# Tokeniser weights loaded third, every engine's stages in another order, the rope sum made in PSUM, and guesses squared on ScalarE

**Trace summary.** One profiled execution on the slowest core, in us unless ns is written; L12 is line 12 of the kernel. 1 busy time (PEld: TensorE's weight loads), 2 busy tenths in 40 slices (PEclk: granted clock), 3 DMA queues, 4 the chain that ended last, 5 costly groups with the idle time before them and its releaser, 6 DMA issues.

```text
span 123.0 us, 1827 instructions; the slowest of 8 cores (118.0 to 123.0 us)
## 1 busy us (share of the span) xinstructions
PE 96.4 (78%) x550; PEld 64.8 (53%) x550; DVE 91.6 (74%) x267; ACT 63.1 (51%) x155; POOL 46.5 (38%) x60
## 2 busy tenths in 40 slices
PE   0089308992796499999479997847999989989897
PEld 0033308861362264648237674524777768588883
DVE  0278299959869983789685779999619899999831
ACT  4573520153544977896494289665751625525020
POOL 6000831950604325570906130422212665854500
PEclk9999955899769999999975699995579999999999
DMA  2979899100000000000000000000000000001111
GB/s 64 240 231 223 204 326 326 58 0 10 4 12 5 0 3 0 0 0 0 0 5 0 3 0 0 0 0 8 0 0 0 0 0 0 3 3 42 39 38 38
DMA packets 5050, 5.79 MB, mean 47 GB/s; under 512 B 608, under 2 KB 4256, under 8 KB 5040
## 3 DMA queue, kind: packets, MB, share of 16 engines
q1 hardware_dynamic: 5040, 5.68, 16.8%
HBM read 5.14 MB, written 0.46 MB: 46 GB/s over the span
## 4 chain that ended last, share of the span: by engine, by line
DVE 35%; PE 34%; POOL 9%; ACT 8%; issue 8%; DMA 3%; SPq 0%; DVEq 0%; POOLq 0%; ACTq 0%
PE bank L1024 11%; PE bank L1058 6%; PE bank_a L1024 4%; DVE wf L653 3%; DMA px<-in_patches 3%; PE bank L1101 3%; DVE wgu_lo L664 2%; DVE wf L658 2%; ACT pt L956 2%; POOL wn L393 2%; POOL rope_s L420 2%; POOL wn L398 2%; PE bank L1134 2%; POOL rope_c L406 2%; DVE fh_lo L817 2%
## 5 line engine op out<-in xcount | busy, mean ns | idle before, releaser
L1058 PE MATMUL bank<-idle 128*128 128x512 bf16 x48 | 14.0, 445 | 6.6 <-DVE idle L455 6.6
L398 POOL TENSOR_TENSOR wn<-wf,w_scale 128x512 f32<-128x512 f32 (+2 forms) x8 | 9.1, 1140 | 22.3 <-DVE wf L658 22.3
L393 POOL TENSOR_TENSOR wn<-wf,w_inv 128x512 f32<-128x512 f32 (+2 forms) x8 | 8.5, 1084 | 13.7 <-DVE w_inv L649 13.7
L1058 PEld LDWEIGHTS bank<-idle 128*128 128x128 bf16 x48 | 5.2, 111 | 12.9 <-DVE idle L455 6.6
L1024 PE MATMUL bank<-wgu_hi,fx_hi 128*113 128x512 f32 (+1 forms) x24 | 10.3, 431 | 0.4 <-DVE fx_lo L771 0.4
L1101 PE MATMUL bank<-wqk_sb,x_t 128*113 128x512 f32 x16 | 9.0, 693 | 1.8 <-DVE rope_n L687 1.2
L1024 PE MATMUL bank<-wgu_lo,fx_hi 128*113 128x512 f32 (+1 forms) x24 | 10.0, 415 | 0.0
L1024 PE MATMUL bank<-wgu_hi,fx_lo 128*113 128x512 f32 (+1 forms) x24 | 9.8, 410 | 0.0
L907 ACT ACTIVATE wa<-wn 128x512 bf16<-128x512 f32 (+2 forms) x8 | 5.0, 632 | 8.5 <-POOL wn L393 8.5
L956 ACT ACTIVATE pt<-bank 113x904 f32<-113x904 f32 x8 | 7.0, 920 | 3.5 <-PE bank L1134 3.5
L440 POOL TENSOR_TENSOR h_quot<-h_hid,hb_inv 113x704 f32<-113x704 f32 (+2 forms) x5 | 6.7, 1331 | 4.1 <-DVE hb_inv L798 2.8
(11 more groups left out here) (179 smaller groups left out, 265.5 us busy)
## 6 DMA issues: line engine op xcount, KB each, us to landing
wf<-in_wgu SPq DMA_DIRECT2D x1, 768.0 KB, 12.1
wp_sb<-in_wp SPq DMA_DIRECT2D x2, 384.0 KB, 10.8
wf<-in_wdown SPq DMA_DIRECT2D x1, 704.0 KB, 6.6
wf<-in_wgu SPq DMA_DIRECT2D x1, 640.0 KB, 10.2
wqk_sb<-in_wqk_t SPq DMA_DIRECT2D x1, 512.0 KB, 7.4
out<-res SPq DMA_DIRECT2D x4, 112.0 KB
px<-in_patches SPq DMA_DIRECT2D x2, 216.0 KB
hx<-in_txt SPq DMA_DIRECT2D x4, 77.0 KB
```

The source lines that it names most:

```text
L393: pool.tensor_tensor(blocks(wn[:, pieces[n]], BLK), blocks(wf[:, pieces[n]], BLK), spread(w_inv[:, piece_blocks(n)], BLK), ALU.mult).then_ ...
L398: pool.tensor_tensor(blocks(wn[:, pieces[n]], BLK), blocks(wf[:, pieces[n]], BLK), spread(w_scale[:, piece_blocks(n)], BLK), ALU.mult).the ...
L1058: pe.matmul(warm_ps, idle_16[:, 0:P], idle_16[:], start=True, stop=True)
```

**Old kernel.**

| | before |
|---|---|
| median of 3 runs | 124.26 us (124.18 to 124.35) |
| the profiled execution | 124.73 us |
| span of its slowest core (core 7) | 123.0 us |
| PE busy | 96.4 us (78%) |
| DVE busy | 91.6 us (74%) |
| ACT busy | 63.1 us (51%) |
| POOL busy | 46.5 us (38%) |
| chain that ended last | DVE 35%, PE 34%, POOL 9%, ACT 8%, issue 8%, DMA 3% |

**Computes.**

```python
def tok(x):                        # 36 image patches of 768 values per sequence
    y = layernorm(patches(x)) * ln1_g + ln1_b
    y = y @ Wp + bp                # Wp: 768 x 256
    return layernorm(y) * ln2_g + ln2_b

def attn(x):                       # differential attention, 16 half heads of 16 values
    q, k = rmsnorm(x @ Wq.T), rmsnorm(x @ Wk.T)
    q, k = rope(q), rope(k)        # x*cos + swapped x*sin
    p = softmax(causal(q @ k.T / sqrt(hd)))
    o = (p[:, 0] - lam * p[:, 1]) @ v
    return (layernorm(o) * (1 - LAMBDA_INIT)) @ Wproj.T

def ffn(x):                        # every operand rounded to FP4 in blocks of 16
    h = silu(fp4_linear(x, w_gate)) * fp4_linear(x, w_up)
    return fp4_linear(h, w_down)

h = concat(tok(x), txt)            # 36 + 77 = 113 rows, 256 columns
h = h + attn(layernorm(h))
h = h + ffn(layernorm(h))
```

**Modification.** The order of the loads changes: patches, columns and the tokeniser weights come first, the feed-forward weights later. The lists of all five engines are put in another order. The rope sum on VectorE goes: TensorE transposes the cosine product and the sine product into the same PSUM tile, the second accumulating on the first. ScalarE squares each guess, and VectorE makes the product of variance and square in one instruction where it took two (an add of epsilon, or a first product, went before). The same is done for the normalisations of the patches, the tokens, the heads and the feed-forward input. The tables of semaphores and tiles follow. Of the re-ordered lists, the starts of three are shown.

```diff
-            def ln_epsilon(s):
+            def ln_check(s):
                 dve.wait_ge(on.ln_aggr, s + 1)
-                dve.tensor_scalar(in_eps[s][0:T], in_mean[s][0:T, 1:2], LN_EPS, None, ALU.add).then_inc(on.ln_eps_added, 1)
-
-            def ln_check(s):
-                dve.wait_ge(on.ln_eps_added, s + 1)
-                dve.wait_ge(on.ln_guessed, s + 1)
-                dve.tensor_scalar(in_check[s][0:T], in_eps[s][0:T], in_guess[s][0:T], in_guess[s][0:T],
-                                  ALU.mult, ALU.mult).then_inc(on.ln_checked, 1)
+                dve.wait_ge(on.ln_gsquared, s + 1)
+                dve.tensor_scalar(in_check[s][0:T], in_mean[s][0:T, 1:2], LN_EPS, in_square[s][0:T],
+                                  ALU.add, ALU.mult).then_inc(on.ln_checked, 1)
 
             def ln_root(s):
                 dve.wait_ge(on.ln_checked, s + 1)
                 newton(dve, in_rstd[s][0:T], in_check[s][0:T], in_guess[s][0:T]).then_inc(on.ln_rooted, 1)
...
-                dve.wait_ge(on.qk_guessed, s + 1)
-                dve.tensor_tensor(qm_half[s][0:T], qk_var[s][0:T], qm_guess[s][0:T], ALU.mult).then_inc(on.qk_checked, 1)
-
-            def qk_check_again(s):
-                dve.wait_ge(on.qk_checked, 2 * s + 1)
-                dve.tensor_tensor(qm_check[s][0:T], qm_half[s][0:T], qm_guess[s][0:T], ALU.mult).then_inc(on.qk_checked, 1)
+                dve.wait_ge(on.qk_gsquared, s + 1)
+                dve.tensor_tensor(qm_check[s][0:T], qk_var[s][0:T], qm_square[s][0:T], ALU.mult).then_inc(on.qk_checked, 1)
 
             def qk_root(s):
-                dve.wait_ge(on.qk_checked, 2 * s + 2)
+                dve.wait_ge(on.qk_checked, s + 1)
                 newton(dve, qm_rstd[s][0:T], qm_check[s][0:T], qm_guess[s][0:T]).then_inc(on.qk_rooted, 1)
...
-            def rope_sum(s):
-                dve.wait_ge(on.qk_cos, s + 1)
-                dve.wait_ge(on.qk_sin, 2 * s + 2)
-                after(dve, on.qkt_made, s - 1)
-                dve.tensor_tensor(qkr[s % 2][0:T, :], qkc[s % 2][0:T, :], qks[s % 2][0:T, :], ALU.add).then_inc(on.qk_roped, 1)
...
+            def ln_square_guess(s):
+                act.wait_ge(on.ln_guessed, s + 1)
+                act.activation(in_square[s][0:T], in_guess[s][0:T], ACT.Square).then_inc(on.ln_gsquared, 1)
...
             def qk_turn(s):
-                pe.wait_ge(on.qk_roped, s + 1)
+                pe.wait_ge(on.qk_cos, s + 1)
+                pe.wait_ge(on.qk_sin, 2 * s + 2)
                 for c in range(2 * KD):
-                    mm = pe.transpose(qkt_ps[:, c, :], qkr[s % 2][0:T, c * P:(c + 1) * P], ident[0:T, 0:T])
+                    for part, first in ((qkc, True), (qks, False)):
+                        mm = pe.matmul(qkt_ps[:, c, :], part[s % 2][0:T, c * P:(c + 1) * P], ident[0:T, 0:T],
+                                       is_transpose=True, start=first, stop=not first)
...
         def sync_program(sp, s):
-            s.load_patches(1); s.load_patches(0); s.load_down(); s.load_lambdas(); s.load_values(); s.load_columns()
-            s.load_basis(); s.load_gate_up(0); s.load_text(1); s.load_text(2); s.load_tokeniser(1)
-            s.load_tokeniser(0); s.load_text(0); s.load_gate_up(1); s.load_projection(); s.load_rows(); s.load_text(3)
-            s.load_qk(); s.place_tokens(0); s.place_tokens(1); s.store(0); s.store(1); s.store(2); s.store(3)
+            s.load_patches(0); s.load_patches(1); s.load_columns(); s.load_tokeniser(1); s.load_tokeniser(0)
+            s.load_down(); s.load_basis(); s.load_text(0); s.load_text(3); s.load_text(2); s.load_rows()
+            s.load_text(1); s.load_projection(); s.load_values(); s.load_lambdas(); s.load_qk(); s.load_gate_up(0)
+            s.place_tokens(0); s.load_gate_up(1); s.place_tokens(1); s.store(0); s.store(1); s.store(2); s.store(3)
...
-            s.patch_sums(); s.fixed_columns(); s.patch_moments(); s.patch_epsilon(0); s.patch_check(0)
-            s.patch_epsilon(1); s.w_maxima(0); s.patch_root(0); s.patch_bias(0); s.w_maxima(1); s.w_scales(0)
-            s.patch_check(1); s.patch_root(1); s.w_inverse(0); s.patch_gain(0); s.patch_bias(1); s.w_round(0)
...
+            s.patch_sums(); s.fixed_columns(); s.patch_moments(); s.patch_check(0); s.patch_root(0); s.patch_bias(0)
+            s.patch_check(1); s.patch_root(1); s.patch_bias(1); s.patch_gain(0); s.patch_gain(1); s.w_maxima(0)
+            s.w_maxima(1); s.w_scales(0); s.token_bias(); s.w_inverse(0); s.token_copy(); s.token_sums(0)
+            s.token_sums(1); s.token_moments(0); s.token_moments(1); s.token_gain(0); s.token_gain(1)
+            s.token_check(0); s.token_root(0); s.token_shift(0); s.token_check(1); s.ln_sums(0); s.token_shift_all(0)
+            s.ln_moments(0); s.w_round(0); s.token_root(1); s.ln_check(0); s.ln_root(0); s.ln_bias(0)
+            s.token_shift_all(1); s.w_round(1); s.token_shift(1); s.w_codes(0); s.w_codes(1); s.ln_sums(1)
+            s.ln_sums(2); s.ln_moments(1); s.ln_moments(2); s.qk_sums(0); s.w_maxima(2); s.ln_check(1); s.ln_check(2)
...
-            s.constants(); s.w_quotients(0); s.w_quotients(1); s.w_dequantise(0); s.w_dequantise(1); s.w_quotients(2)
-            s.w_quotients(3); s.w_quotients(4); s.w_quotients(5); s.w_quotients(6); s.sines(0); s.cosines(0)
-            s.cosines(1); s.sines(1); s.w_dequantise(2); s.w_quotients(7); s.sines(2); s.cosines(2); s.w_dequantise(3)
...
+            s.constants(); s.w_quotients(0); s.w_quotients(1); s.w_dequantise(0); s.w_dequantise(1); s.sines(0)
+            s.cosines(0); s.w_quotients(2); s.w_quotients(3); s.sines(1); s.cosines(1); s.w_quotients(4)
+            s.w_quotients(5); s.sines(2); s.cosines(2); s.w_quotients(6); s.sines(3); s.cosines(3); s.w_dequantise(2)
```

More of the change, by code:

```diff
@@ L171, in early_fusion @@
         in_mean, out_mean = each("in_mean", [P, 2]), each("out_mean", [P, 2])
[L172 to L175, removed]
+        in_shift, in_log, in_guess, in_square, in_check, in_rstd = (
+            each(f"in_{n}", [P, 1]) for n in ("shift", "log", "guess", "square", "check", "rstd"))
+        out_shift, res_log, res_guess, res_square, res_check, res_rstd = (
+            each(f"res_{n}", [P, 1]) for n in ("shift", "log", "guess", "square", "check", "rstd"))
         xn, x_t = pair("xn", [P, D]), pair("x_t", [P, KD, T])
         sq = sb("sq", [P, 2 * SH, HD + 1])
-        qk_var, qm_log, qm_guess, qm_half, qm_check, qm_rstd = (
-            each(f"qk_{n}", [P, 2 * SH]) for n in ("var", "log", "guess", "half", "check", "rstd"))
-        qkn, qkc, qks, qkr = (pair(f"rope_{n}", [P, 2 * D]) for n in "ncsr")
+        qk_var, qm_log, qm_guess, qm_square, qm_check, qm_rstd = (
+            each(f"qk_{n}", [P, 2 * SH]) for n in ("var", "log", "guess", "square", "check", "rstd"))
+        qkn, qkc, qks = (pair(f"rope_{n}", [P, 2 * D]) for n in "ncs")
         k_t, q_blk = pair("k_t", [P, KD, T]), pair("q_blk", [P, KD, SLOTS, T])
@@ L185, in early_fusion @@
         inv_sum, ratio = each("inv_sum", [P, NH]), each("ratio", [P, NH])
-        z_var, zm_log, zm_guess, zm_half, zm_check, zm_rstd = (
-            each(f"z_{n}", [P, NH]) for n in ("var", "log", "guess", "half", "check", "rstd"))
+        z_var, zm_log, zm_guess, zm_square, zm_check, zm_rstd = (
+            each(f"z_{n}", [P, NH]) for n in ("var", "log", "guess", "square", "check", "rstd"))
         w1 = sb("w1", [P, 2, NH, VD])
@@ L196, in early_fusion @@
         px_st, px_mean, px_used = sb("px_st", [P, 2, 6]), pair("px_mean", [P, 2]), pair("px_used", [P, PD], BF16)
-        px_bias, px_eps, px_log, px_guess, px_check, px_rstd = (
-            pair(f"px_{n}", [P, 1]) for n in ("bias", "eps", "log", "guess", "check", "rstd"))
+        px_bias, px_log, px_guess, px_square, px_check, px_rstd = (
+            pair(f"px_{n}", [P, 1]) for n in ("bias", "log", "guess", "square", "check", "rstd"))
         p_t = sb("p_t", [P, KP, PT * PR + 1])
@@ L203, in early_fusion @@
         st2, mean2 = pair("st2_", [P, 6]), pair("mean2_", [P, 2])
[L204 removed]
+        tok_log, tok_guess, tok_square, tok_check, tok_rstd = (
+            pair(f"tok_{n}", [P, 1]) for n in ("log", "guess", "square", "check", "rstd"))
         wv_raw, wproj_raw, basis_sb = sb("wv_raw", [P, KD, D]), sb("wproj_raw", [P, KD, D]), sb("basis_sb", [P, P])
@@ L404, in cosines @@
                 pool.wait_ge(on.qk_scaled, s + 1)
-                after(pool, on.qk_roped, s - 1)
+                after(pool, on.qkt_made, s - 1)
                 pool.tensor_tensor(blocks(qkc[s % 2][0:T, :], HD), blocks(qkn[s % 2][0:T, :], HD),
@@ L473, in patch_moments, with patch_check @@
                 dve.bn_aggr(px_mean[0][0:PR], px_st[0:PR]).then_inc(patch_moments_made[0], 1)
-            def patch_epsilon(i):
+            def patch_check(i):
                 dve.wait_ge(patch_moments_made[i], 1 + i)
[L477 to L483, removed]
+                dve.wait_ge(on.patch_gsquared, i + 1)
```

(110 more changed lines are left out.)

110 lines of the change are left out of this document (10 added, 100 removed).

**Predicted.** The tokeniser's late start and VectorE were taken to bound the first 85 us. A start 5 us earlier, less VectorE's 3 to 4 us of added work partly filling gaps, left about 3.5 us: 120.8 us, range 117.0 to 124.0.

**After the run.** Faster: a run takes 6.4% less time than it did.

The changed kernel takes 116.19 us (median of 4 runs, 115.75 to 119.94) against 124.31 us before. The ratio is 0.936 (95% interval 0.930 to 0.941), so it is about 8 us faster; 120.8 us was forecast, with 117.0 us as the lower end.

The account below looks back on a forecast made before the run.

Parts of the forecast that it names:

- The tokeniser matmuls start at about 13 us and the first attention norm at about 25 us, 5 us earlier.: Start of the kernel: with weights loaded third and no weight work between patch stages, the first attention norm comes 5 us earlier.
- VectorE loses some 6 us of work by the rope sums and the roots.: VectorE: four rope sums, 2.8 us, and 20 small instructions, under 3.8 us, go; together some 6 us less.
- The rounding of weights that moves into attention: Attention: some 9 us of feed-forward weight rounding falls there, so VectorE has some 3 to 4 us more to do.
- VectorE fills its gaps a little better.: First attention norm to first feed-forward matmul, 55 us with VectorE busy 45: fuller gaps leave about 3.5 of 5 us.
- VectorE bounds the stretch, so less work shortens it.: Attention up to the feed-forward part: VectorE is a bound, busy 10.59 of 12 us, then 12.74 of 13 us.
- The feed-forward part has about the same work after as before, and so adds nothing to the sum.: Behind the first 85 us: about the same feed-forward work after as before; the change acts only ahead of it.
- The late weight pieces hold up attention (126 us).: Attention, strongest way to slower: late pieces hold up GpSimd and VectorE, last weight group some 2 us later, 126 us.

**Why the prediction was right in direction and wrong in size.**

The largest single cause of the 8.1 us is the load order: with the old loads put back alone into the changed kernel it took 122.87 us, 6.7 us more, and the first attention norm came at 31.50 us instead of 25.43, with all later stretches unchanged. The loads need the other parts, though. Without the new arithmetic the new order and loads gave 120.96 us, and the new arithmetic without them gave 125.24 us, no gain on the 124.3 us before. The second cause is TensorE's clock, which the forecast left out of its sum: some 2.4 us in attention and 2.0 us in the gate-and-up part go with it.

- *The tokeniser matmuls start at about 13 us and the first attention norm at about 25 us, 5 us earlier.* Right: 12.67 us and 25.43 us. The norm was at 30.14 us.
- *VectorE loses some 6 us of work by the rope sums and the roots.* Right in size in the new lists: putting both back into the changed kernel made VectorE busy 52.5 instead of 45.8 us between the first attention norm and the first feed-forward matmul, 6.7 us. In the old lists the same arithmetic saved it 3.3 us there.
- *The rounding of weights that moves into attention puts 9 us on VectorE there, so that it has 3 to 4 us more to do, and only about 3.5 of the 5 us remain.* This step failed. From that norm to the first feed-forward matmul the slowest core took 2.7 us less (55.20 to 52.51), not some 1.5 us more. One term was too large: VectorE's busy time rose by 0.8 us only (44.97 to 45.81), as 5.8 us of work left the start and not 9 (19.35 to 13.57 us, with the old arithmetic in the new lists and loads). The other term was missing: the mean granted clock of this stretch rose from 0.89 to 0.97. On cores at full clock the stretch was 51.10 us before and 50.84 us after, so the work itself gave 0.3 us, and the other 2.4 us go with the clock: in the kernel before, TensorE was busy 44.50 us in this stretch on the slowest core and 40.02 us on the one core at full clock, with VectorE's work the same. What keeps the clock higher in attention was not separated.
- *VectorE fills its gaps a little better.* The forecast granted the gaps some 2 us of the added work. At full clock the new lists and loads with the old arithmetic gave VectorE 52.43 us of work instead of 44.67, 7.8 us more, and the stretch grew by 5.2 us (51.10 to 56.34); so the gaps took 2.5 us. Between the slowest cores the same change looks far cheaper, 2.2 us for 7.5 us of work (55.20 to 57.40), but there the clock rose from 0.89 to 0.94.
- *VectorE bounds the stretch, so less work shortens it.* Half right. In the old lists 3.3 us less work shortened nothing, and VectorE waited for ScalarE's squares of the heads instead (5.5 us in place of 1.4). In the new lists, where VectorE was idle for 3.9 of 56.3 us at full clock, 6.6 us less work gave 5.5 us.
- *The feed-forward part has about the same work after as before, and so adds nothing to the sum.* This step failed too: the work is nearly the same, its time is not. From the first gate-and-up matmul to the end it is 36.3 us instead of 37.7. Before, the gate-and-up part began with matmuls at the lower clock level, 0.43 us apart up to 90.2 us, and took 22.65 us; now it takes 19.21 us at full clock. Old lists at full clock took 20.6 us (two cores of the kernel with the new arithmetic alone), so some 2.0 us of the 3.4 go with the clock. Three groups of idle matmuls now stand just ahead of this part; with these put back behind it the clock fell again on six of eight cores, the part took 21.34 us, and the kernel 118.48 us. On the two cores whose clock stayed full it took 20.1 us, so 0.9 us of that loss is the place of the groups and 1.3 us the clock. The Trainium skill, "TensorE: Matmul & The Clock Gate", Part 1, says that an idle array runs at 1.2 GHz and a busy one at 2.4 GHz. The trace agrees, with starts 0.43 us apart and then 0.23 us.
- *Given back:* the end, from the first matmul of the down projection on, is 2.0 us longer. It is as long in all kernels with the new lists (17.0 to 17.1 us), also where VectorE has 10.2 us of work left in it and not 11.0, so it belongs to the lists; which move in them does it was not tried.
- *The late weight pieces hold up attention (126 us).* This did not happen: with the weights loaded late, attention was not longer, 50.84 us against 51.10 at full clock.

So the 120.8 us missed by 4.6 us. The start was near the forecast, so the miss lies in the two steps that failed: 4.2 us in attention and 1.4 us in the feed-forward part, 5.6 us of span, of which 0.3 us were lost again at the start and 0.7 us do not show in the times. Neither the range, down to 117.0 us, nor the way to 126 us had a term for the clock.

These effects are not a sum. The loads (6.7 us), the arithmetic (4.8 us) and the idle matmuls (2.3 us) come to 13.8 us when each is undone by itself, more than the 8.1 us there are. That would fit new lists that alone are slower than the old ones, but neither the new lists alone nor the new loads in the old lists were run.

**What to carry to other kernels.**

Before pricing work that moves, compare stretches at the same granted clock, core by core: 7.8 us of added work cost 5.2 us at full clock and seemed to cost 2.2 us across slowest cores of different clocks. Work taken from an engine that waits can gain nothing: ask whether the list lets it use the gain. In this kernel a chain that started 6.1 us later ended later by as much, so the load that the first stage waits for goes first. A few idle matmuls in the gaps ahead of a dense stretch cost nothing that the traces show (50.8 us of attention at full clock with them and without), and kept the clock up in it.

**What the runs showed of the hardware that was not expected.**

In two places a sum of two SBUF tiles on VectorE waited out an instruction of GpSimd that was under way. With the arithmetic of before in the new lists the rope sum stands just behind GpSimd's rope product, and GpSimd starts its next product of weights at once. The timeline of that kernel:

```profile
43.91 1.06 POOL L393 TENSOR_TENSOR wn<-wf,w_inv 128x512 f32<-128x512 f32 x1
43.99 1.53 DVE L694 TENSOR_TENSOR rope_r<-rope_c,rope_s 113x512 f32<-113x512 f32 x1
...
60.13 0.69 DVE L694 TENSOR_TENSOR rope_r<-rope_c,rope_s 113x512 f32<-113x512 f32 x1 [1.64 <-POOL rope_c L406]
```

The sum that starts 0.08 us behind GpSimd's product of weights takes 1.53 us and ends 0.55 us after it; alone it takes 0.69 us. The other one that was caught starts 0.53 us behind such a product, takes 1.54 us and ends 0.56 us after it. The mean of the four rope sums rose from 0.69 us in the kernel before to 1.11 us. The Trainium skill, "SBUF — State Buffer", section "SBUF: two separate sides", says that VectorE and GpSimd share a pair of ports as an exclusive lock for the whole instruction; these rows agree. So part of what the rope sum cost in the new order, 1.7 of its 4.5 us on VectorE, is this wait; with the sum made in PSUM VectorE has no such instruction.

The start is not constant either. In the one profiled execution of the changed kernel the first attention norm came between 21.82 and 25.43 us on the eight cores, which run the same program; in the kernel before between 29.57 and 30.17 us. Why is not known.
